# Prologue, tile step and handover to the recurrence rearranged in a one-core attention and GRU kernel

## The edit

ScalarE fills `vbd` with zeros from the zeroed `oT`, where VectorE did it by a memset ahead of its block sums. The prologue's `keep_warm` calls, products that nobody reads, go from 6, 5, 4, 6 to 8, 5, 4, 11, 3. `cond_col(1)` moves up by one piece, and `scores(0, ...)` stands ahead of `block_products(2, ...)`. The scaling of `w_f` and the gate biases move from ahead of VectorE's first tile step into its eighth. In the tile step, `softmax_mask` stands ahead of `add_proj`, `scores` and `transpose_attn` ahead of `spread_proj`, `transpose_probs` ahead of `cond_col`. The rests of the GRU weights are computed by GpSimd and no longer by VectorE. At the handover the activation table is asked for before the last attention output is copied; the state part of the first reset gate is multiplied in the last tile step; the first step's reset and update gates take their input part by plain float32 products from `xf`; the remaining fills follow in another order.

```diff
--- before.py
+++ after.py
...
         carrier = sb("carrier", [P, 3])
+        table_probe = sb("table_probe", [P, 1])
...
+            def rest_of_gru_weights(i):
+                w, w_r = (w_ih[:, i, :], [r[:, i, :] for r in w_ih_r]) if i < C else (
+                    w_f[:, :, :], [r[:, :, :] for r in w_f_r])
+                pool.wait_ge(w_hi, i + 1)
+                nc.gpsimd.tensor_tensor(w_r[1], w, w_r[0], ALU.subtract).then_inc(w_lo, 1)
...
                         inverse_std(g + 2)
+                    if g == NG - 2 and i > 0:
+                        rest_of_gru_weights(i - 1)
...
+            act.wait_ge(warm_zeros, 1)
+            copy_out(vbd[:, :, :, :, :].rearrange("p f h b n -> p (f h b) n"),
+                     oT[:, 0, :].unsqueeze(1).to_broadcast([P, (HG + 1) * GH * TB, TH * VW])).then_inc(vbd_zero, 1)
...
                     tile_step(g, i)
+            nc.scalar.activation(table_probe[:, :], vec[:, 0:1], ACT.Sigmoid)
...
-            def gates(t):
-                for gate, dst, mm, done, b0 in (("r", rg, g_r, s_r, 0), ("z", zg, g_z, s_z, 2)):
-                    act.wait_ge(mm, t + 1)
-                    for c in range(C):
-                        nc.scalar.activation(dst[:, c, :], gate_part(gate, c, t), ACT.Sigmoid,
-                                             bias=brz[:, b0 + c:b0 + c + 1]).then_inc(done, 1)
+            def sigmoid(t, gate):
+                dst, mm, done, b0 = {"r": (rg, g_r, s_r, 0), "z": (zg, g_z, s_z, 2)}[gate]
+                act.wait_ge(mm, t + 1)
+                for c in range(C):
+                    nc.scalar.activation(dst[:, c, :], gate_part(gate, c, t), ACT.Sigmoid,
+                                         bias=brz[:, b0 + c:b0 + c + 1]).then_inc(done, 1)
+            def candidate(t):
...
             act.wait_ge(x1_out, C * (B // TB))
-            for u in range(3):
+            for u in range(2):
...
             for t in range(S):
-                gates(t)
+                sigmoid(t, "r")
+                if t == 0:
+                    round_input(2)
+                sigmoid(t, "z")
+                candidate(t)
...
         def _(dve):
-            nc.vector.memset(vbd[:, :, :, :, :], 0.0).then_inc(vbd_zero, 1)
...
-            dve.wait_ge(l_gru, 4 * DMA)
-            nc.vector.tensor_tensor(w_f[:, :, :], w_f[:, :, :],
-                                    row[:, R_FSC, :].unsqueeze(1).to_broadcast([P, C, E]), ALU.mult).then_inc(w_ready, 1)
-            nc.vector.tensor_tensor(brz[:, :], vec[:, V_BIH:V_BIH + 4], vec[:, V_BHH:V_BHH + 4],
-                                    ALU.add).then_inc(w_ready, 1)
-            def rest_of_gru_weights(i):
-                w, w_r = (w_ih[:, i, :], [r[:, i, :] for r in w_ih_r]) if i < C else (
-                    w_f[:, :, :], [r[:, :, :] for r in w_f_r])
-                dve.wait_ge(w_hi, i + 1)
-                nc.vector.tensor_tensor(w_r[1], w, w_r[0], ALU.subtract).then_inc(w_lo, 1)
+            def gru_constants():
+                dve.wait_ge(l_gru, 4 * DMA)
+                nc.vector.tensor_tensor(w_f[:, :, :], w_f[:, :, :], row[:, R_FSC, :].unsqueeze(1).to_broadcast([P, C, E]),
+                                        ALU.mult).then_inc(w_ready, 1)
+                nc.vector.tensor_tensor(brz[:, :], vec[:, V_BIH:V_BIH + 4], vec[:, V_BHH:V_BHH + 4],
+                                        ALU.add).then_inc(w_ready, 1)
...
                     cond_normalise(g + 2)
+                if n + 1 < NT:
+                    softmax_mask(n + 1, (n + 1) % 2)
...
                     add_proj(g + 2, ps_a)
-                if n + 1 < NT:
-                    softmax_mask(n + 1, (n + 1) % 2)
...
                     mean_and_variance(g + 2)
-                if g == NG - 2 and 0 < i:
-                    rest_of_gru_weights(i - 1)
...
                     residual(n - 1, (n - 1) // GT, (n - 1) % GT)
+                if g == 1 and i == 3:
+                    gru_constants()
...
             pe.wait_ge(warm_zeros, 1)
-            keep_warm(6)
+            keep_warm(8)
...
             block_products(1, ps_m[:, :])
-            keep_warm(6)
+            keep_warm(11)
...
             cond_row(1)
+            keep_warm(3)
...
             work_ahead(0, 0, 0)
+            cond_col(1)
             work_ahead(0, 0, 1)
-            cond_col(1)
...
             work_ahead(0, 2, 1)
+            pe.wait_ge(b_out_done, 1)
+            scores(0, 0, 0, first=True)
...
             block_products(2, ps_m[:, :])
-            pe.wait_ge(b_out_done, 1)
-            scores(0, 0, 0, first=True)
+            def from_state(t, gates, first=False):
+                old = hT[:, (t + 1) % 2, :, :]
+                for which in gates:
+                    done = {"r": g_r, None: g_n, "z": g_z}[which]
+                    col = {"r": 0, "z": E, None: 2 * E}[which]
+                    for c in range(C):
+                        for m in range(C):
+                            dst = gate_part(which, m, t) if which else ps_o[:, m * B:(m + 1) * B]
+                            last = nc.tensor.matmul(dst, w_hh[:, c, col + m * P:col + (m + 1) * P], old[:, c, :],
+                                                    start=c == 0 and (first or (which is None and m == 0)),
+                                                    stop=(c == C - 1),
+                                                    skip_group_check=True)
+                    if not first:
+                        last.then_inc(done, 1)
...
                     transpose_y(g + 1, norm_ahead and g > 0)
-                if norm_ahead and i == 2:
-                    pe.wait_ge(q_out, 2 * g + 4)
-                    spread_proj(g + 2, ps_a)
...
                     transpose_attn(n - 1)
+                if norm_ahead and i == 2:
+                    pe.wait_ge(q_out, 2 * g + 4)
+                    spread_proj(g + 2, ps_a)
+                transpose_probs(n, n % 2, first=(n == 0))
...
                     cond_col(g + 2)
-                transpose_probs(n, n % 2, first=(n == 0))
...
                 probs_v(n, g, i)
+                if n == NT - 1:
+                    pe.wait_ge(l_gru, 4 * DMA)
+                    pe.wait_ge(sc_out, 2 * NT)
+                    from_state(0, ("r",), first=True)
...
-            def from_input(gate, m, t, read):
+            def last_in_bank(gate, m, t):
...
                     last += 1
+                return last
+            def from_input_exactly(gate, t):
+                for m in range(C):
+                    for c in range(C):
+                        last = nc.tensor.matmul(
+                            gate_part(gate, m, t).rearrange("p (g b) -> p g b", g=NG),
+                            w_ih[:, c, GATE_COL[gate] + m * P:GATE_COL[gate] + (m + 1) * P], xf[:, c, :, t, :],
+                            start=False, stop=(c == C - 1), skip_group_check=True)
+                return last
+            def from_input(gate, m, t, read):
+                last = last_in_bank(gate, m, t)
...
-            def from_state(t, gates):
-                old = hT[:, (t + 1) % 2, :, :]
-                for which in gates:
-                    done = {"r": g_r, None: g_n, "z": g_z}[which]
-                    col = {"r": 0, "z": E, None: 2 * E}[which]
-                    for c in range(C):
-                        for m in range(C):
-                            dst = gate_part(which, m, t) if which else ps_o[:, m * B:(m + 1) * B]
-                            last = nc.tensor.matmul(dst, w_hh[:, c, col + m * P:col + (m + 1) * P], old[:, c, :],
-                                                    start=(which is None and c == 0 and m == 0), stop=(c == C - 1),
-                                                    skip_group_check=True)
-                    last.then_inc(done, 1)
...
-            pe.wait_ge(l_gru, 4 * DMA)
...
             pe.wait_ge(x1_out, C * (B // TB))
+            from_input_exactly("r", 0).then_inc(g_r, 1)
+            pe.wait_ge(pt_out, 2 * NT)
+            from_state(0, ("z",), first=True)
             pe.wait_ge(w_lo, C + 1)
-            for gate, m in (("r", 1), ("r", 0)):
-                from_input(gate, m, 0, None)
-            from_state(0, ("r",))
...
                 from_input("n", m, 0, None).then_inc(n_filled, 1)
-            for m in (1, 0):
-                from_input("z", m, 0, None)
-            from_state(0, ("z",))
-            refill(0)
-            for t in range(1, S):
+            from_input_exactly("z", 0).then_inc(g_z, 1)
+            from_input("r", 0, 1, (s_r, C))
+            from_input("r", 1, 1, (s_r, C))
+            from_input("z", 0, 1, (s_z, C))
+            pe.wait_ge(h_done, C)
+            from_state(1, ("r", None))
+            from_input("z", 1, 1, (s_z, C))
+            from_state(1, ("z",))
+            refill(1)
+            for t in range(2, S):
```

## What the kernel has to compute

```python
x = x + attn(cond(x))                       # [128, 32, 256]
x = x + ffn(gru(cond_2048, x))

def cond(x):                                # per batch
    block_repr = x.reshape(B, 8, 4, H).sum(axis=2)
    keys = block_repr @ Wk.T;  keys = keys / rms(keys) * rms_weight
    attended = softmax(keys @ q) @ block_repr
    return layernorm(x + attended @ Wo.T) * ln_gamma + ln_beta

def attn(h):
    q, k, v = split(h @ W_attn + b_attn, 3)
    scores = causal(q @ k.T / sqrt(8)) + alibi
    return softmax(scores) @ v @ W_proj + b_proj

def cell(h, x):                             # GRU, 32 steps in sequence
    gi = x @ W_ih + b_ih;  gh = h @ W_hh + b_hh
    r = sigmoid(i_r + h_r);  z = sigmoid(i_z + h_z)
    n = tanh(i_n + r * h_n)
    return (1 - z) * n + z * h

def ffn(x):  return x @ (weight * scale_weight[:, None]).T + bias
```

## Baseline

| | |
|---|---|
| median of 3 executions | 467.66 us (466.80 to 468.63) |
| the profiled execution's own time | 468.63 us |
| its span | 466.8 us |
| busy: PE, DVE, ACT, POOL | 434.6, 336.7, 242.2, 104.9 us |
| granted clock, whole span | 0.98 |
| 25-30 and 30-35 us: clock; PE busy | 0.84 and 0.50; 2.60 and 4.25 us of 5 |
| 50-55 and 55-60 us: clock; PE busy | 1.00 and 0.66; 1.60 and 5.00 us of 5 |
| 70-100 us: clock; PE busy | 1.00; 29.34 us of 30 |
| 255-260 and 260-265 us: clock; PE busy | 1.00 and 0.66; 3.39 and 4.91 us of 5 |
| L496 ACT copy into `masked`, 1,024 columns | 1.047 us |
| L887 DVE `w_f_r` rest, in the chain at 257.17 us | 1.45 us |
| chain that ended last | PE 81%, DVE 12%, ACT 3%, issue 3%, POOL 1% |

### One profiled run, no edit

The page is one execution under the profiler, slowest core; times in us unless marked ns, Lnnn a source line. Parts: engine busy times, 40 slices in busy tenths (PEclk is TensorE's granted clock), DMA queues, the critical chain, the costliest instruction groups (busy, mean ns, idle before and its releaser), DMA issues.

```text
span 466.8 us, 13469 instructions
## 1 busy us (share of the span) xinstructions
PE 434.6 (93%) x5446; PEld 355.5 (76%) x5446; DVE 336.7 (72%) x1012; ACT 242.2 (52%) x562; POOL 104.9 (22%) x124
## 2 busy tenths in 40 slices
PE   6779699999999999999999868999999999999994
PEld 4547467787786777877778658789998999999984
DVE  5563869778697787877889963667686867667665
ACT  1444556749567485585766453444444444444431
POOL 6241533335425354351341220000000000000000
PEclk8979899999999999999999899999999999999999
DMA  8611422512415134141311200000010101010001
GB/s 298 259 39 36 134 83 63 154 31 78 136 48 155 38 84 136 48 115 29 89 42 53 69 4 0 2 1 24 24 40 7 46 1 47 0 46 23 24 24 67
DMA packets 34268, 30.36 MB, mean 65 GB/s; under 512 B 4128, under 2 KB 29344, under 8 KB 34208
## 3 DMA queue, kind: packets, MB, share of 16 engines
q1 hardware_dynamic: 34208, 29.51, 20.0%
HBM read 16.91 MB, written 8.39 MB: 54 GB/s over the span
## 4 chain that ended last, share of the span: by engine, by line
PE 81%; DVE 12%; ACT 3%; issue 3%; POOL 1%; DVEq 0%; POOLq 0%; ACTq 0%
PE ps_a L1074 11%; PE ps_s L1280 6%; PE ps_t L1280 6%; PE ps_o L1280 6%; PE ps_m L1165 6%; PE ps_t L1136 5%; PE ps_s L1123 5%; PE ps_s L1252 5%; PE ps_a L1083 5%; PE ps_t L1252 5%; PE ps_a L1252 4%; PE ps_m L1252 4%; PE ps_o L1147 3%; PE ps_a L1021 3%; PE ps_m L1157 2%
## 5 line engine op out<-in xcount | busy, mean ns | idle before, releaser
L474 POOL TENSOR_TENSOR sc<-masked,mx 128x512 f32<-128x512 f32 x32 | 46.4, 1449 | 124.7 <-DVE mx L802 124.7
L1074 PE MATMUL ps_a<-yT_r,w_qkv_r 128*128 128x512 f32 x192 | 52.8, 426 | 0.9 <-ACT yT_r L530 0.9
L794 DVE COPY_PREDICATED masked<-kst,ps_s 128x512 f32<-128x512 int32 x64 | 43.9, 734 | 3.4 <-PE ps_s L1123 3.2
L1074 PEld LDWEIGHTS ps_a<-yT_r,w_qkv_r 128*128 128x128 f32 x192 | 37.3, 202 | 11.6 <-issue 3.1
L564 ACT ACTIVATE sc<-sc 128x512 f32<-128x512 f32 x64 | 37.0, 622 | 8.4 <-DVE sc L808 7.0
L802 DVE TENSOR_REDUCE mx<-masked 128x16 f32<-128x512 f32 x64 | 40.4, 672 | 0.0
L662 ACT ACTIVATE zg<-ps_t,brz 128x128 f32<-128x128 f32 x64 | 20.1, 364 | 38.7 <-PE ps_t L1280 38.7
L937 DVE SCALAR_TENSOR_TENSOR rg<-ps_o,vec,rg 128x128 f32<-128x128 f32 x64 | 19.5, 347 | 27.1 <-PE ps_o L1280 23.2
L496 ACT ACTIVATE pT<-ps_t 128x512 f32<-128x512 f32 x64 | 35.0, 602 | 6.7 <-PE ps_t L1136 5.9
L1123 PE MATMUL ps_s<-kbd,qn 64*32 64x256 f32 x1024 | 36.3, 382 | 0.6 <-DVE masked L794 0.6
L1280 PEld LDWEIGHTS ps_s<-hT,w_hh 128*128 128x128 f32 x256 | 33.1, 191 | 4.5 <-DVE hT L955 2.4
(11 more groups left out here) (123 smaller groups left out, 857.0 us busy)
## 6 DMA issues: line engine op xcount, KB each, us to landing
xf<-in_x_feat SPq DMA_DIRECT2D x8, 512.0 KB, 4.1
xg<-in_x_tok SPq DMA_DIRECT2D x8, 512.0 KB, 4.9
kbd<-kn SPq DMA_DIRECT2D x128, 32.0 KB, 1.9
v_dram<-vn SPq DMA_DIRECT2D x16, 256.0 KB, 2.7
vbd<-v_dram SPq DMA_DIRECT2D x64, 64.0 KB, 2.0
out_feat<-ost SPq DMA_DIRECT2D x16, 256.0 KB, 2.0
w_qkv<-in_wqkv SPq DMA_DIRECT2D x1, 768.0 KB, 7.5
w_ih<-in_wih SPq DMA_DIRECT2D x1, 768.0 KB, 10.3
```

The costliest lines, as they stand in the source:

```text
L474: nc.gpsimd.tensor_tensor(shifted, kept, m.unsqueeze(2).to_broadcast([P, NH // 2, S]), ALU.subtract).then_inc(sc_sub[1], 1)
L794: nc.vector.copy_predicated(kept, keep.unsqueeze(1).to_broadcast([P, NH // 2, S]), ps_s[:, h * 512:(h + 1) * 512].rearrange("p (h k) -> p ...
L1074: last = nc.tensor.matmul(bank, w_qkv_r[a][:, c, first_col + m * P:first_col + (m + 1) * P], yT_r[b][:, c, :], start=(a == b == c == 0), s ...
```

## Forecast, written ahead of the run

TensorE was taken as the limit from about 60 us, with chains across engines in the prologue and at the handover. Gains of 10.2 + 2.3 + 3.5 = 16.0 us, with 1 us kept back, gave 452.7 us, range 448 to 459.

## Timing with the edit

The edit saved 2.9% of the run time.

The changed kernel takes 454.15 us (median of 4 executions, 453.62 to 456.94), the kernel before 468.14 us (466.80 to 469.29). The ratio is 0.9714, 95% interval 0.9665 to 0.9763. The forecast was 452.7 us, range 448 to 459.

What follows compares the result with a forecast made beforehand.

Steps and rivals of the forecast that it cites:

- 3 us at the start of the prologue: Prologue: without VectorE's 4.33 us of zeroing ahead of the first block sums, the chain's start was to shorten by 3 us.
- 2.3 us from fillers at the first twelve key products: Prologue: filler products were to hold the clock, so twelve key products take 2.80 us, not 5.10, gaining 2.3 us.
- 1.5 us for the weight scaling: Ahead of the first tile step: the 1.45 us scaling leaves VectorE's chain, claimed to gain 1.5 us.
- 1.7 us for the second group's key products: Prologue: after a shorter pause the next twelve key products were to fall from 4.54 us to near 2.80, gaining 1.7 us.
- Scores ahead of the block products, 1.7 us: Prologue: first scores no longer stand behind 1.72 us of block products, claimed to gain 1.7 us.
- The order changes inside the tile step move almost nothing: Tile steps: the reordering was claimed to gain almost nothing, since TensorE hardly pauses there (busy 29.34 of 30 us).
- End of attention, 2.3 us: End of attention: last weight remainders go to GpSimd, VectorE loses 1.45 us before a 0.66 clock; claimed gain 2.3 us.
- Handover, 3.5 us: Attention to recurrence: earlier state products, four exact products per first gate, one refill of about 1.4 us later; about 3.5 us gained.
- 1 us kept back for late loads: Whole kernel: 1 us held back from the gains for loads arriving later than the chain now asks for them.

## Looking back

### Why the prediction was right, and four terms of it were not

The forecast was 452.7 us, the kernel takes 454.15 us, and 16.0 us of gains were added up against 14.0 us measured (14.9 us between the two profiled executions). The main cause of the gain is that TensorE's pauses became shorter in four places (the prologue, the tile steps, the end of attention, the handover to the recurrence), and that the clock no longer falls behind them: its idle time goes from 32.2 to 21.0 us, its busy time from 434.6 to 430.9 us. Undone alone, from trace points: the order in the tile steps is worth 2.98 us, the new handover 2.45 us, the rests of the GRU weights on GpSimd 2.25 us, the fillers 1.30 us, the value buffer on ScalarE 1.22 us. The scores ahead of the third block products are worth 1.72 us by the two traces (from the end of the value products to the first softmax mask 2.89 us before, 1.17 us after); this part was not tried alone. These come to 11.9 of the 14.9 us. Another 1.6 us are the clock at the first block products, which two parts protect together. The rest, 1.4 us, was not separated: moving the weight scaling and moving a column product ahead had no run of their own.

- **3 us at the start of the prologue, for the zeroing of the value buffer that VectorE no longer does.** The first block products end 2.70 us earlier, so the sum was right, the cause only partly. With the value buffer back on VectorE they start at 8.07 us as in the kernel before, yet take 1.97 us where that took 3.59 us. Thus 1.62 us of the gain are the clock, kept by more fillers or by a shorter pause, whichever is there, and about 1.1 us the zeroing. ScalarE's fill took 4.48 us (forecast 5.1 us; 1.047 us for each 1,024 columns would be 5.2) and was done at 6.50 us, ahead of its next work at 8.98.
- **2.3 us from fillers at the first twelve key products (5.10 us down to 2.80): the step failed by its size.** They take 3.50 us at the full clock, in three pieces, with 0.18 us of waiting for VectorE's rests of `yT` between, so 1.4 us are gained there; the 2.80 us are those of twelve products in one piece. With the old fillers back the clock fell to 0.50 again, and 1.30 us were lost in the profiled execution. That one had the highest clock of the four (0.990; 0.985 in the others, which took 1.6 to 2.8 us longer), so 1.30 us can be too little for the fillers as a whole. The stretch from the first block products to the value products gained 2.20 us; 0.3 us of it are a wait of TensorE that went when a column product was moved ahead. The Trainium skill says in "TensorE: Matmul & The Clock Gate", Part 1, that the clock has two levels only, half and full. The trace agrees: 1.2 GHz (0.50) in the whole stretch from 25 to 30 us with the old fillers, 2.4 GHz (1.00) with the new.
- **1.5 us for the weight scaling and 1.7 us for the second group's key products, both ahead of the first tile: the step failed.** The weight scaling left VectorE's chain and the twelve key products of the second group ran at the full clock, but the first tile came only 1.11 us nearer (13.21 us from the first softmax mask to the first tile's reciprocal before, 12.10 us after). Key products ran from 55.02 to 59.63 us before, 4.61 us with a granted clock of 0.66 from 55 to 60 us, and from 47.34 to 51.90 us after, 4.56 us with a pause. So of the 1.5 us 1.06 us came, as the products start 6.76 us behind the first softmax mask, 7.82 us before, and wait then for ScalarE's rounding of `yT`; of the 1.7 us 0.05 us came. After four of them TensorE stands 1.23 us until GpSimd has subtracted the rests of `yT`, 2.96 us of work. Before, the slow products covered this: GpSimd was through at 56.01 us, and the twelve ran without a pause. With these subtractions given to VectorE the wait fell to 0.20 us, but the next wait, 0.46 us on VectorE's block weights, took half of that, and the first tile came about 0.5 us nearer. The work itself is 3.33 us in two pieces, not the 2.80 us of twelve products in one piece. The forecast had neither that wait nor the pieces. The Trainium skill ("GPSIMD Engine Reference", the comparison of `tensor_tensor` with VectorE) has GpSimd at 1.96 times VectorE's time; for this subtraction the traces have 1.28 us against 0.69 us, 1.9 times (1.61 us for the last one ahead of the first tile, the longest of 14).
- **Scores ahead of the block products, 1.7 us:** 1.72 us, right.
- **"The order changes inside the tile step move almost nothing": wrong.** The page had TensorE busy 29.34 us of 30, and the forecast took 98% for all. The missing 0.66 us were, for the most part, two waits of 0.29 to 0.30 us a group, on the rest of the projection and on the block weights, in each of six groups, and the new order hides both: 29.75 us of 30 behind 100 us. With the old order alone put back, the way from tile 1 to tile 24 took 170.60 us against 167.62, and 2.07 us of the difference are TensorE's idle time.
- **End of attention, 2.3 us for the last weight rests on GpSimd:** between tiles 27 and 29 the lead over the kernel before grows by 2.32 us, and with the rests back on VectorE 2.25 us are lost. Here the step was right in cause and size: the 1.46 us on VectorE lengthen TensorE's pause from 0.87 to 2.29 us, and the clock falls behind it (0.68 from 250 to 255 us).
- **Handover, 3.5 us: the cause was right, a term was half its size.** 2.5 us were gained, and 2.45 us were lost with the old handover put back. The exact products of one gate take 1.13 and 0.89 us. The forecast names four of them for each gate but no price; its 3.5 us come out with about 0.45 us a gate: four calls leave eight rows in the trace, as one gate's state products do (eight rows, 0.89 us). The two together are the 1.1 us that are missing. The gain is the 1.4 us of waiting for rounded inputs that is gone, and 0.89 us of state products moved into a pause ahead of the last projection; exchanging rounded fills for exact products and more refills brings 0.2 us. The early table request brings nothing on this path: the load of 1.28 us ran beside TensorE's unbroken products before as well. The Trainium skill ("ScalarE: Activation LUTs", What ACT_TABLE_LOAD costs) gives 1283 ns for the load, which agrees.
- **1 us kept back for late loads:** one new wait of TensorE for a load appeared, 0.64 us ahead of the product of tile 29, for the values. It is the only one:

```profile
251.33 0.80 PE L1162 MATMUL ps_o<-vbd,pT 128*32 128x40 f32 x64 [0.64 <-DMA vbd<-v_dram]
```

The overestimates (0.3 at the start, 1.0 at the fillers, 2.1 at the first tile step, 1.0 at the handover), 0.45 us lost between tiles 24 and 27, which the forecast did not have, and the underestimates (2.9 at the tile steps, 0.9 around the first key products beyond the fillers) nearly cancel: 16.0 us become 14.9. That is luck. The time was hit better than the parts.

### What to carry to other kernels

Judge a reorder by the waits that the trace lists in a period and how often it repeats: 0.6 us of idle in 30 is 2% that looks like noise, and its removal was one of the largest parts here (2.98 us). When slow-clock products are sped up, look for what had been ready just in time behind them; that wait takes part of the gain. Two cures for the same fall of the clock are not additive, and undoing one shows nothing of what both protect.

### What the runs showed that was not expected

The pause ahead of the first tile step is on the edge of the clock's fall. The prologue is the same in the changed kernel and in the runs with the old tile order, with the GRU rests on VectorE and with the old handover. In two of these four profiled executions the clock fell there (0.50 from 50 to 52 us in one), and the same eight key products took 3.50 and 3.68 us in place of 2.13. That is 1.4 to 1.6 us of chance in a kernel whose executions spread from 453.62 to 456.94 us. The Trainium skill ("TensorE: Matmul & The Clock Gate", Part 1) calls the number of slow products at the start of one kernel variable from run to run; here, in its middle, too, one stretch of the same program ran at either level.

Each execution also has its mean granted clock. For the changed kernel it is 1.000, 1.000 and 0.999 at 453.62, 453.68 and 454.62 us, and 0.993 at 456.94 us, so the longest execution is the one with a lower clock. Where in it the clock fell isn't shown, as it has no trace. Nor is the clock all of the spread: with the rests of the second group on VectorE two executions at 1.000 took 452.37 and 454.55 us, and with the old tile order one at 0.999 took 457.66 us and two at 0.996 took 457.71 and 457.77 us.

VectorE's two block sums took 2.02 us while ScalarE filled the value buffer, 1.74 us without it at a later time. Why is open, as loads landed in both cases.
